# Register loads of the weight offsets in the first mixture of experts, placed between other products

## What was changed

The 11 loads stand in a function `load_offset` and are called one at a time: three among the shared expert's last products (blocks 0, 1 and 2), and the others in the loop over the blocks, each three blocks ahead of its use. The wait for the offsets stands ahead of the first.

```diff
--- before.py
+++ after.py
@@ -2381,6 +2381,11 @@
             def routed(b):
                 return lambda a, n: sw.all[:, ds(offsets[b] + (ROW + a), n)]
 
+            offsets = []
+
+            def load_offset(b):
+                offsets.append(nc.tensor.value_load(offset[0:1, b:b + 1], min_val=0, max_val=(E0 - 1) * ROW))
+
             starts = {a: j for j, (a, _) in enumerate(LOADED)}
             router.logits(pe, logits, XT)
             pe.wait_ge(sw.shared_loaded, 16)
@@ -2398,22 +2403,25 @@
             up(2, shared)
             turn_hidden(0)
             up(3, shared)
+            pe.wait_ge(offset_ready, 1)
+            load_offset(0)
             turn_hidden(1)
             down_(0, shared)
+            load_offset(1)
             turn_hidden(2)
             down_(1, shared)
+            load_offset(2)
             turn_hidden(3)
             down_(2, shared)
             down_(3, shared)
-            pe.wait_ge(offset_ready, 1)
-            offsets = [nc.tensor.value_load(offset[0:1, b:b + 1], min_val=0, max_val=(E0 - 1) * ROW)
-                       for b in range(BLOCKS)]
             turn_rows(0)
             turn_rows(1)
             pe.wait_ge(sw.loaded, 16 * E0)
             for b in range(BLOCKS + 2):
                 if b < BLOCKS:
                     up(TPB + b, routed(b))
+                if b + 3 < BLOCKS:
+                    load_offset(b + 3)
                 if b + 2 < BLOCKS:
                     turn_rows(b + 2)
                 if 1 <= b <= BLOCKS:
```

## What the kernel has to compute

```python
logits = x @ router_w
expert_idx = jnp.argmax(logits, axis=-1)
score = jax.nn.sigmoid(jnp.max(logits, axis=-1))
xs = x * score[:, None]
for e in range(n_experts):                       # 8
    m = (expert_idx == e)[:, None]
    xe = jnp.where(m, xs, 0.0)
    h = jax.nn.silu(xe @ gate_w[e]) * (xe @ up_w[e])
    out = out + jnp.where(m, h @ down_w[e], 0.0)
shared = jax.nn.silu(x @ shared_gate_w) * (x @ shared_up_w) @ shared_down_w
return (out + shared)
```

## The kernel as it stood

| | |
|---|---|
| time, median of 3 runs (lowest to highest) | 1003.71 us (987.48 to 1069.8) |
| profiled execution: its own time, its span | 996.53 us, 994.4 us |
| spans of the cores | 966.8 to 994.4 us |
| PE busy | 829.4 us (83%) |
| DVE, ACT, POOL busy | 541.4, 445.5, 365.2 us |
| the first mixture in the span | router's first product at 569.7 us, last block's result copied at 631.5 us |

### One profiled run, no edit

How to read it: one execution, slowest core, us unless ns; L and a number is a source line. 1 busy time by engine, 2 the same in 40 slices (tenths; PEclk the granted TensorE clock), 3 DMA queues, 4 the chain that set the end, 5 groups by cost and what they waited for, 6 DMA issues and landing times. The chain is left out here.

```text
span 994.4 us, 22772 instructions; the slowest of 8 cores (966.8 to 994.4 us)
## 1 busy us (share of the span) xinstructions
PE 829.4 (83%) x9199; PEld 596.5 (60%) x9199; DVE 541.4 (54%) x1207; ACT 445.5 (45%) x1204; POOL 365.2 (37%) x328
## 2 busy tenths in 40 slices
PE   6665899978899788896958679569998999997998
PEld 4234666756667566674857545435555666666787
DVE  4876765777557676678623233359874233344311
ACT  3543564644736446564633322228882433334111
POOL 1539903497224973349802110195401000000122
PEclk8898997989979889999958979789999999999999
DMA  4168910078200771007090032135900025000461
GB/s 135 75 153 174 255 39 1 2 193 201 66 1 1 191 204 46 1 3 212 25 343 3 9 112 77 53 101 122 289 2 1 1 66 207 1 1 1 122 204 44
DMA packets 54599, 92.81 MB, mean 93 GB/s; under 512 B 7712, under 2 KB 24000, under 8 KB 54336
## 3 DMA queue, kind: packets, MB, share of 16 engines
q1 hardware_dynamic: 53840, 90.05, 32.3%
q0 software_dynamic: 384, 1.05, 0.3%
q10 hardware_dynamic: 272, 0.26, 0.1%
HBM read 85.42 MB, written 7.36 MB: 93 GB/s over the span
## 5 line engine op out<-in xcount | busy, mean ns | idle before, releaser
L713 POOL TENSOR_TENSOR KQ<-KT,dec 128x512 f32<-128x512 f32 x100 | 150.0, 1536 | 4.2 <-PE bankQ L1022 4.2
L1022 PE MATMUL bankP<-XT,W 128*128 128x512 f32 x192 | 107.7, 687 | 11.5 <-DVE VT L1397 7.8
L2186 POOL TENSOR_TENSOR e_sg<-e_sg,e_share 128x256 f32<-128x256 f32 x16 | 11.5, 725 | 202.4 <-DMA e_share_rem<-share 172.7
L887 ACT ACTIVATE R<-Rc 32x256 f32<-32x256 f32 x160 | 66.0, 412 | 30.6 <-DVE Rc L1564 28.8
L1022 PE MATMUL bankQ<-KQ 128*32 128x32 f32 (+2 forms) x2432 | 49.0, 211 | 32.5 <-issue 21.9
L769 POOL TENSOR_TENSOR yrs<-yms,mhalf 128x4 f32<-128x4 f32 x16 | 16.2, 1014 | 152.2 <-DVE yms L1418 152.2
L1022 PEld LDWEIGHTS bankQ<-KQ 128*32 128x32 f32 (+1 forms) x2432 | 43.4, 120 | 46.7 <-issue 32.8
L1022 PEld LDWEIGHTS bankP<-XT,W 128*128 128x128 f32 x192 | 37.0, 215 | 47.8 <-issue 27.3
L2823 ACT ACTIVATE c_s<-c_s,c_nmax 128x512 f32<-128x512 f32 x64 | 45.9, 717 | 22.9 <-DVE c_nmax L2901 22.9
L2126 PE MATMUL e_bank_up<-XT_hid,e_gu 128*128 128x256 f32 (+1 forms) x216 | 49.4, 385 | 3.5 <-DVE e_hT L2198 2.0
L1501 DVE TENSOR_TENSOR KQ<-QT,dec 128x1024 f32<-128x1024 f32 x28 | 48.1, 1718 | 0.1
(11 more groups left out here) (347 smaller groups left out, 2025.5 us busy)
## 6 DMA issues: line engine op xcount, KB each, us to landing
dec<-decay SPq DMA_DIRECT2D x128, 256.0 KB, 5.1
s_all<-in_L_ffn_all SPq DMA_DIRECT2D x9, 768.0 KB, 14.5
e_gu<-in_L_ffn_gate_up SPq DMA_DIRECT2D x9, 736.0 KB, 8.7
l_W<-in_L_ffn_kv_wT SPq DMA_DIRECT2D x8, 512.0 KB, 9.4
e_dn<-in_L_ffn_down SPq DMA_DIRECT2D x9, 384.0 KB, 10.7
W<-in_L_attn_Wv SPq DMA_DIRECT2D x4, 512.0 KB, 5.7
W<-in_L_attn_Wk SPq DMA_DIRECT2D x4, 512.0 KB, 8.5
W<-in_L_attn_Wq SPq DMA_DIRECT2D x4, 512.0 KB, 10.6
```

The lines of the kernel that those rows point to most:

```text
L713: last = nc.gpsimd.tensor_tensor(out[:, v], a[:, v], b[:, v], ALU.mult)
L887: last = nc.scalar.activation(Qd[near(j), eight(h), near(j)], Rc[near(j), eight(h), :], ACT.Copy)
L1022: return nc.tensor.matmul(out, lhsT, rhs, start=first, stop=last)
```

## Expected

The prediction took TensorE to bound the kernel where the change acts, and summed 3 + 1.5 - 0.5 = 4 us of gain (0.4%). It expected 994 us, with a range of 977 to 1012.

## Measured

The kernel now needs 0.53% less time.

| | before | after |
|---|---|---|
| median of 23 runs (lowest to highest) | 998.74 us (987.48 to 1080.22) | 991.1 us (986.39 to 1089.37) |
| ratio, 95% interval | | 0.9947 [0.9927, 0.9967] |
| profiled execution: its own time, its span | 996.53 us, 994.4 us | 989.37 us, 987.3 us |

The medians hold runs in which one die was disturbed; the ratio leaves those out, so it is the number to go by. It is a gain of 0.53%, on some 995 us about 5.3 us, with an interval of 3.3 to 7.3 us.

A forecast was written before the change was run, and what follows sets the result against it.

The forecast's parts named there:

- The hole is the register loads: Ahead of the first row transpose: 6.11 us of TensorE idle time put down to 11 register loads, about 0.55 us each.
- Three loads among the shared products hide, or cost 1.65 us at worst: Shared expert's last products: with three loads among them, the last ends between 588.1 and 589.8 us; 1.65 us more at worst.
- What is left is the wait for the rows, and 3 us are gained: First row transpose: starts near 591.2 us instead of 594.22, then waiting for the rows' transfer; gains about 3 us.
- Half of the 3 us of clock comes back, 1.5 us: Behind the hole: low clock costs about 3 us in up products and transposes; a shorter hole returns half, 1.5 us.
- Eight loads in the loop cost 0.5 us in all: Loop over the blocks: each load stands behind an up product of 1.88 us that should cover it; 0.5 us lost in all.
- The rival: Loop: loads hold TensorE there too, 4.4 us, plus 1.65 among shared products; 3 us lost, some 1000 to 1007 us.
- Nothing behind the mixture takes the gain back: Behind the mixture: the 4 us gain stays, since the next block waits for the last one's rows.

## Afterwards

### Why the prediction was right, and which terms were off

The main cause of the gain is this: 11 register loads, 0.66 us each, stood with no product to run under them, and the change put a queued product in front of each. TensorE's idle time there was 6.1 us on every core. With the loads spread, the first row transpose comes 5.15 us earlier (mean of the eight cores), and the blocks behind it take 1.33 us less, because the clock no longer falls on most of them; 6.5 us in all, where the kernel's time fell by 5.3 us, with an interval of 3.3 to 7.3 (ratio 0.9947 [0.9927, 0.9967]).

The forecast was 994 us, a gain of 4 us. The time was 991.1 us. The gain is what can be compared, since 994 us starts from 998 us, a time that the forecast does not name. Point by point:

- **The hole is the register loads.** Right. With each load done three times the first transpose came 14.4 us later on all cores and the kernel took 1.0175 [1.0141, 1.0209] of its time: time in that hole is time at the end. The price of a load was put at 0.555 us, hole by number, and is 0.66: the loads start about 1.1 us before the last product ends, and that part was never idle time.
- **Three loads among the shared products hide, or cost 1.65 us at worst.** They hide. With three loads moved there and eight left in the old place, the down products had no idle time, and the first transpose came 2.16 us earlier.
- **What is left is the wait for the rows, and 3 us are gained.** The mechanism was right, and this term was the one that was mis-sized: 5.15 us instead of 3. The landing was read on the slowest core, where the rows' load is issued 3.7 us behind the first down product. The eight cores have 0.9 to 3.7, a mean of 1.9. On two cores of the changed kernel with 3.6 and 3.8 the hole shrank by 3.5 us, much as forecast; on the three with the least there was hardly a hole left. The load follows the scatter of the rows: on two cores of the kernel before it was issued 2.5 and 2.4 us behind the last scatter's issue, which came 1.4 us ahead of the first down product on the one and 1.3 us behind it on the other. Why the scatter stands so differently stays open.
- **Half of the 3 us of clock comes back, 1.5 us.** It was 1.33 us, and that the two are so near is in part luck. The 3 us hold for the core that was read and one other; on the mean of the eight the clock cost 1.9 us, and of that not half but some 70% came back. Before, all eight cores had a granted clock of 0.50 in the first 3 us behind the hole and took 35.3 to 36.9 us for the blocks; after, six kept it and took 33.9 to 34.0, and two did not, with 35.6 and 36.7. That the clock does this, and not the transfers which land at the same time, is shown from both sides. With all 11 loads among the shared products a core with a DMA share of 1.09 and full clock did the first up product in 1.92 us, against 3.62 on the slowest core before. With each load done three times the transfers were long over (DMA share 0.00), the clock was 0.50, and it took 3.62 us.
- **Eight loads in the loop cost 0.5 us in all.** They cost nothing that can be measured: a turn takes 3.02 us with and without, and with all 11 loads ahead of the loop the blocks took 34.0 us, not less. The rival, that they hold TensorE there too (4.4 us lost), is out.
- **Nothing behind the mixture takes the gain back.** No run speaks against it. The stretch behind the blocks took 364.0 us before and 363.6 after, which resolves some 3 us only; with each load done three times the 15.1 us added ahead of it came out as 17 us more in the kernel's time, with an interval of 14 to 21.

The sum erred by these parts: 2.15 us too little for the hole, 0.2 too much for the clock, 0.5 too much as cost, from 4 to 6.5 us in the traces.

The Trainium skill says in "Advanced Engine Details and Errata", section "Sequencer Loop", that engine instructions are pushed into a queue, and that while a control instruction executes in the sequencer's own code, other engine instructions can be read and queued.

### What to carry to other kernels

A run of register loads on an engine is idle time with the releaser "issue", and no row names it: count the loads, and put each behind a product that takes longer than the load (here 0.66 us), no more in one place than the queued work covers. Moving only some of them leaves the rest on the path. Before sizing what will bound the stretch next, read its time on all cores, not on the slowest alone: here it ranged over 2.8 us.

### What was not expected of the hardware

- Two cores of the same execution waited 2.6 us each for the transfer of their rows; one kept full clock (1.00) and the other had 0.50 for some 6 us after it. The length of the hole alone does not say which: another core lost the clock behind a hole of 1.58 us, and two kept it behind one of 1.4 us. In the kernels whose hole was left empty, every core lost it behind holes of 3.9 us and more.
- Identity transposes put between the loads, a pair each 0.66 us, kept TensorE busy for about two thirds of the hole and did not hold the clock; it fell to 0.58 among them, and the rest of them ran at half speed, so that the filled hole was 0.9 us longer than the empty one.
